# Count matrices copied from DRAM to DRAM into the chunk layouts of the last convolution, during the first attention

**Profiler page.** The page is one execution under the profiler, slowest core; times in us unless marked ns, Lnnn a source line. Parts: engine busy times, 40 slices in busy tenths (PEclk is TensorE's granted clock), DMA queues, the critical chain, the costliest instruction groups (busy, mean ns, idle before and its releaser), DMA issues. The chain is left out here.

```text
span 3741.9 us, 54085 instructions
## 1 busy us (share of the span) xinstructions
PE 3231.3 (86%) x21337; PEld 3069.4 (82%) x21337; DVE 1709.5 (46%) x3362; ACT 1163.9 (31%) x2086; POOL 542.1 (14%) x695
## 2 busy tenths in 40 slices
PE   7856886788986789993979799999999999999898
PEld 7746875687985778882976489999999999999898
DVE  6767876753323876646767612222231212311212
ACT  3352332324434322233424312223332222312122
POOL 0001000011110631102420021111112111111110
PEclk9958887797997989995989899999999999999999
DMA  2221101131122121102132223232332313122322
GB/s 81 62 40 39 43 7 23 29 97 38 29 68 94 48 50 49 39 25 91 46 99 78 58 59 84 64 91 81 82 88 58 84 50 83 50 59 74 95 57 70
DMA packets 270476, 230.53 MB, mean 62 GB/s; under 512 B 97923, under 2 KB 257609, under 8 KB 270152
## 3 DMA queue, kind: packets, MB, share of 16 engines
q1 hardware_dynamic: 157202, 160.50, 15.4%
q10 hardware_dynamic: 112950, 65.63, 6.3%
HBM read 192.13 MB, written 33.96 MB: 60 GB/s over the span
## 5 line engine op out<-in xcount | busy, mean ns | idle before, releaser
L3277 PE MATMUL psum<-p_w_hi,h_lo 128*125 128x384 f32 (+1 forms) x1680 | 533.6, 318 | 45.3 <-POOL p_w_lo L3040 32.0
L3278 PE MATMUL psum<-p_w_lo,h_hi 128*125 128x384 f32 (+1 forms) x1680 | 531.3, 316 | 0.0
L3280 PE MATMUL psum<-p_w_hi,h_hi 128*125 128x384 f32 (+1 forms) x1680 | 530.8, 316 | 0.0
L3338 PE MATMUL psum<-p_c_st,p_v_lo 125*128 125x312 f32 (+1 forms) x1800 | 511.5, 310 | 15.7 <-ACT p_c_st L3099 15.7
L2401 PE MATMUL psum<-v,g_e 125*125 125x193 f32 (+4 forms) x2320 | 429.2, 345 | 93.3 <-DVE g_e L2201 93.2
L3338 PE MATMUL psum<-p_c_st,p_v_hi 125*128 125x312 f32 (+1 forms) x1800 | 508.9, 308 | 0.0
L2401 PEld LDWEIGHTS psum<-v,g_e 125*125 125x125 f32 x2320 | 387.5, 203 | 126.4 <-DVE g_e L2201 57.2
L3099 ACT CAST p_c_st<-p_c 125x624 fp32r<-125x624 uint16 (+2 forms) x450 | 286.3, 680 | 394.6 <-DMA p_c<-c_dram 215.7
L3181 DVE TENSOR_TENSOR p_v_lo<-psum,p_v_hi 125x384 fp32r<-125x384 f32 (+1 forms) x210 | 109.2, 520 | 549.6 <-ACT p_v_hi L3115 549.5
L3277 PEld LDWEIGHTS psum<-p_w_hi,h_lo 128*125 128x125 f32 x1680 | 316.1, 188 | 50.9 <-POOL p_w_lo L3040 29.7
L3338 PEld LDWEIGHTS psum<-p_c_st,p_v_lo 125*128 125x128 f32 x1800 | 338.6, 191 | 17.8 <-ACT p_c_st L3099 17.8
(11 more groups left out here) (308 smaller groups left out, 5740.0 us busy)
## 6 DMA issues: line engine op xcount, KB each, us to landing
p_c<-c_dram ACTq DMA_DIRECT2D x45, 761.7 KB
p_w_raw<-in_L_gnn_w_rel_dram SPq DMA_DIRECT2D x96, 192.0 KB
p_c<-c_dram ACTq DMA_DIRECT2D x30, 610.4 KB
p_c<-c_dram ACTq DMA_DIRECT2D x15, 766.6 KB
p_w_raw<-in_L_gnn_W_dram SPq DMA_DIRECT2D x84, 128.0 KB
c_dram<-counts SPq DMA_DIRECT2D x15, 610.4 KB
p_scale<-inv_dram SPq DMA_DIRECT2D x54, 156.0 KB, 5.2
p_xin<-x_dram SPq DMA_DIRECT2D x50, 125.0 KB
```

Source lines behind the costliest of these rows:

```text
L3277: pe.matmul(prod, lo[:, b, cols], w_hi[:, slot, :w], start=(b == 0), stop=False)
L3278: pe.matmul(prod, hi[:, b, cols], w_lo[:, slot, :w], start=False, stop=False)
L3280: ins = pe.matmul(prod, hi[:, b, cols], w_hi[:, slot, :w], start=False, stop=end)
L3338: return pe.matmul(ps[:, 2 + u % UB, :n], v[:, b, off:off + size], counts_at[:, :n], start=start, stop=stop, skip_group_check=True)
```

**Starting point.**

- time, median of 3 runs: 3734.01 us (3733.95 to 3736.0)
- the profiled execution's own time: 3743.74 us
- its span in the profile: 3741.9 us
- busy: TensorE / VectorE / ScalarE / GpSimd: 3231.3 (86%) / 1709.5 (46%) / 1163.9 (31%) / 542.1 (14%) us
- mean granted TensorE clock: 0.919
- first attention, about: 375 to 545 us of the span
- last convolution: 2137 us to the end
- DMA queue of SyncE (q1): 157202 packets, 160.50 MB
- DMA queue of ScalarE (q10): 112950 packets, 65.63 MB

**Computes.**

```python
def gat_conv(x, src, dst, W, a_src, a_dst, bias, H, C, n):        # first layer: H=4, C=192
    h = (x @ W).reshape(n, H, C)
    s_src = (h * a_src).sum(-1)
    s_dst = (h * a_dst).sum(-1)
    e = jax.nn.leaky_relu(s_src[src] + s_dst[dst], NEG_SLOPE)
    emax = jax.ops.segment_max(e, dst, num_segments=n)
    ee = jnp.exp(e - emax[dst])
    denom = jax.ops.segment_sum(ee, dst, num_segments=n)
    alpha = ee / denom[dst]
    out = jax.ops.segment_sum(alpha[:, :, None] * h[src], dst, num_segments=n)
    return out.reshape(n, H * C) + bias
...
def rgcn_conv(h, src, dst, edge_type, w_rel, w_root, bias):       # last layer, three times
    num_nodes = h.shape[0]
    xw = jnp.einsum('nd,rde->rne', h, w_rel)
    msg = xw[edge_type, src]
    onehot = jax.nn.one_hot(edge_type, NUM_REL, dtype=h.dtype)
    count = jax.ops.segment_sum(onehot, dst, num_segments=num_nodes)
    inv = jnp.where(count > 0, 1.0 / jnp.maximum(count, 1.0), 0.0)
    msg = msg * inv[dst, edge_type][:, None]
    agg = jax.ops.segment_sum(msg, dst, num_segments=num_nodes)
    return agg + h @ w_root + bias
```

**Patch.** Two further DRAM tensors hold each count matrix once more, chunk by chunk: copy 0 in the five chunks of 250 columns, copy 1 in the four of 312 or 314, each chunk laid out so that a partition's ten blocks are contiguous (5,000 to 6,280 B). The 27 chunks (3 relations x 9) are copied from `c_dram`, DRAM to DRAM, by transfers that ScalarE issues in the first attention, one in each of the steps 0 to 26, behind that step's exponential. The loads of the last convolution read these copies instead of `c_dram`, one contiguous piece per partition, and the buffer `c16` is addressed flat. The last convolution begins its loads after all 27 copies are in.

```diff
+TURNED = [(0, 312), (312, 312), (624, 312), (936, 314)]
+NATURAL = [(c, 2 * P) for c in range(0, N, 2 * P)]
...
+        self.c_copies = [nc.dram_tensor(f"c_copy{copy}", (REL, P, NT * N), U16, kind="Internal").ap() for copy in range(2)]
         self.c_out = ctx.enter_context(nc.semaphore("c_out"))
+        self.c_copied = ctx.enter_context(nc.semaphore("c_copied"))
...
+    def flat(self, r, part):
+
+        copy, c = part
+        at, n = (NATURAL, TURNED)[copy][c]
+        start = r * P * NT * N + P * NT * at
+        return self.c_copies[copy].rearrange("r p m -> (r p m)")[start:start + P * NT * n].rearrange("(p m) -> p m", p=P)
+
+    def chunked(self, r, part):
+
+        copy, c = part
+        return self.flat(r, part).rearrange("p (b n) -> p b n", n=(NATURAL, TURNED)[copy][c][1])
+
+
+COPIES = [(r, copy, c) for copy in range(2) for r in range(REL) for c in range(len((NATURAL, TURNED)[copy]))]
...
@@ attention, ScalarE
                     if m + 1 < total:
                         exponential(m + 1)
+                    for r, copy, c in copies[m:m + 1]:
+                        at, width = (NATURAL, TURNED)[copy][c]
+                        act.dma_start(k.chunked(r, (copy, c)), k.c_dram[r][:, :, at:at + width]).then_inc(k.c_copied, 16)
                     if b == 0 and p:
                         take(p - 1)
...
@@ convolve
-        c16 = sb("c16", [P, 2, NT, span], U16) if relations else None
+        c16 = sb("c16", [P, 2, NT * span], U16) if relations else None
...
+        def counts_of(s, b0, b1):
+
+            at, n = layers[s.layer].chunks[s.c]
+            if not relations:
+                return k.ctot[:, b0:b1, at:at + n]
+            return c16[:, s.chunk % 2, b0 * n:b1 * n].rearrange("p (b n) -> p b n", n=n)
...
-                        act.dma_start(c16[:, s.chunk % 2, :, :n], layer.counts[s.r][:, :, at:at + n]).then_inc(c_in[s.chunk % 2], 16)
+                        act.dma_start(c16[:, s.chunk % 2, :NT * n],
+                                      k.flat(layer.counts[s.r], (0 if layer.natural else 1, s.c))).then_inc(
+                                          c_in[s.chunk % 2], 16)
...
-                    src = c16[:, s.chunk % 2, 2 * p:2 * p + 2, :n] if relations else k.ctot[:, 2 * p:2 * p + 2, at:at + n]
+                    src = counts_of(s, 2 * p, 2 * p + 2)
                     act.copy(c_st[:, m % CS, :, :n], src).then_inc(c_made, 1)
 
                 if relations:
                     act.wait_ge(k.inv_out, 16)
+                    act.wait_ge(k.c_copied, 16 * len(COPIES))
                     load_counts(a_steps[0])
                     load_counts(a_steps[1])
...
-                        attention(nc, k, "g0", 4, 192, v, k.parts[:, :, 0:4], rows=rows0, given=2)
+                        attention(nc, k, "g0", 4, 192, v, k.parts[:, :, 0:4], rows=rows0, given=2, copies=COPIES)
...
-            counts = [k.c_dram[r] for r in range(REL)]
+            counts = list(range(REL))
```

More of the change, by code:

```diff
@@ L1857, in attention @@
 def attention(nc, k, tag, heads, ch, v, parts, rows=None, given=0, bias=None, diag=None, slots=6, e=None, fill=(), more=None,
-              fill_x=None, ahead_in=None):
+              fill_x=None, ahead_in=None, copies=()):
     cw = min(ch, 256)
@@ L2700, in __init__ @@
         if self.natural:
-            self.chunks = [(c, min(2 * P, N - c)) for c in range(0, N, 2 * P)]
+            self.chunks = NATURAL
         else:
-            self.chunks = [(0, 312), (312, 312), (624, 312), (936, 314)]
+            self.chunks = TURNED
     def units(self, g, c):
@@ L3049, in rests @@
                         m = NT * s.chunk + b
-                        src = c16[:, s.chunk % 2, b, :n] if relations else k.ctot[:, b, at:at + n]
+                        src = counts_of(s, b, b + 1)[:, 0]
                         if m:
```

**Predicted.** TensorE was taken as the limit in the last convolution, ScalarE's copy issues as the price in the first attention: 3734 - 50 + 114 = about 3798 us, a little on top for DRAM copies, 3802 us; range 3742 to 3880.

**Outcome.** Run time went up by 1.5%.

The changed kernel takes 3789.22 us (median of 4, 3787.24 to 3794.65) beside 3735.01 us for the kernel before on the same chip: ratio 1.0151, 95% interval 1.0138 to 1.0164. It is 54 us, 1.5%, slower. One of the four executions of the kernel before took 9084.36 us, and the ratio is taken without it.

What follows compares the result with a forecast made beforehand.

Steps and rivals of the forecast that it cites:

- 114 us lost in the first attention: First attention: ScalarE held by issuing 27 copies; 26 x 8.8 = 229 us needed where the copies spanned 115 us.
- 50 us gained in the last convolution: Last convolution: TensorE's count waits end, its weight wait shortens by some 6 us, steadier clock 5 us; about 50 us.
- a few us on top: Whole kernel: a little added for copies that read and write DRAM at once, from about 3798 to 3802 us.
- ScalarE is held by its own issues until the copy before is nearly through, and that is the price: First attention: each copy issue holds ScalarE, a step lasts about 8.8 us, adding about 114 us with nothing to hide it.
- 8.8 us a copy: First attention: time per copy, from twelve stores of 1,250 short rows that held SyncE 106.12 us.
- The 12 steps behind stay as they were: First attention: the 12 steps after the copies were to take no longer than before.
- The contiguous loads end TensorE's wait for counts, 38.5 us: Last convolution: TensorE's waits for ScalarE's staging of counts, 22.8 + 15.7 = 38.5 us, were to end.
- and that is gained: Last convolution: the 38.5 us of ended count waits were counted in the gain of about 50 us.
- The start would gain 6 us, the clock 5: Last convolution: wait for weights, 21.7 us, shortened by some 6 us; steadier work keeps the granted clock up, 5 us.
- Later stages unchanged, the copies long done when needed: After the first attention: later stages stay as they were, and copies are long done when the last convolution asks.

**Why the time came out inside the forecast, with both of its terms too large.**

The forecast was a slowdown of 67 us (3802 us, range 3742 to 3880): 114 us lost in the first attention, less 50 us gained in the last convolution, and a few us on top. Measured: 54 us slower, 3789.22 us. Direction and size held; neither term did. With the copies alone the kernel lost 65.8 us, with the contiguous loads alone it gained 16.8, and the two errors, 48 and 33 us, went opposite ways. That the sum came out close is luck.

**Main cause of the slowdown: the copies' work on the DMA engines, put into a stage that passes scores through DRAM between heads.** The 27 copies read 18.75 MB and write as much (the queue's 84.38 MB less 65.63), and the DMA share of 377 to 560 us rose from 0.11 to 0.63. That stage has a chain of its own at each change of heads: SyncE stores a small row of scores, waits, loads it spread over all partitions, VectorE scores with it, ScalarE takes exponentials. SyncE could begin the first of these only when an earlier store of single scores had landed (a wait of 32.4 us, where 6.1 were before), and VectorE stood 28.93 us for the row. When the next head began, 39.1 us were lost. The stage grew from 169.1 to 237.9 us, and the kernel with the copies alone lost 65.8 us, all of it there. The Trainium skill, DMA: Bandwidth & Descriptors, Issuing engines are not separate DMA queues, says that DMAs begun by different engines run on the same 16 DMA engines and interleave; by that rule the copies meet SyncE's small transfers on the same engines whoever issues them, and the runs agree: 3790.16 us with GpSimd issuing, 3789.22 with ScalarE.

**"ScalarE is held by its own issues until the copy before is nearly through, and that is the price": the holds are seen, but they do not set the price.** Their median is 4.70 us, the longest 14.15, and ScalarE stood 71.2 us for them. But with the same copies issued by the idle GpSimd no exponential was held, and the time was the same, 3790.16 us: three waits for score rows, 44.13, 21.34 and 15.41 us, took the holds' place. The first exponentials of the second, third and fourth head came 67.3, 136.3 and 193.8 us behind the first one with the holds, and 70.2, 137.7 and 199.7 without them. The holds of the first head show no cost of their own: VectorE waited until 442.92 us for the next head's row, and without the holds that head began no sooner. With the same bytes in 125 long pieces per copy the issues took 0.70 us, and the cost was still 43 us over the kernel with the contiguous loads alone. So roughly 43 us go with the traffic and the other 28 or so of the change's 71 (54 + 17) with the 1,250 short pieces. Whether those 28 come by the holds or by the slower row loads was not separated.

**"8.8 us a copy": the size was misread.** It was read from one timeline row, twelve stores from 53.91 us on, 106.12 us. Such a row is a merged one and runs from the first start to the last end, gaps included. By itself each of these stores held SyncE 0.750 to 8.275 us, median 5.044, and the bursts of three took about 14 us each with idle time between. The copies were like that (median 4.698). An issue starts with its exponential and not behind it, so where ScalarE was held a step lasted as long as the issue: the one at 411.18 us took 4.91, and the next exponential started at 416.13. By the forecast's own sum 26 steps at 4.7 us are 122 us, 7 more than before, and the kernel would have come out at about 3691 us, faster (an estimate from these numbers). Measured were 173 us, where 116 were before: 57 more, with a wait of 22.79 us for a score row among them, which the forecast did not have. The misread price stood in for the waits that were left out.

**"The 12 steps behind stay as they were": missed.** They took 64.7 us instead of 52.7, since the last head's row was late as well (a wait of 11.14 us, where 4.03 were before).

**"The contiguous loads end TensorE's wait for counts, 38.5 us": right; "and that is gained": wrong.** The wait fell to 1.2 us. But in the last step's closing chunks VectorE adds the rows of x, which come by loads of SyncE: VectorE needs each before it can go on, only two are in the air, and they share the DMA engines with weights, stores and counts. Relieved of the counts, TensorE ran ahead of VectorE and met that chain: 20.2 us of waiting for `v_lo`, which VectorE makes behind it (0.5 before), and 16.9 us instead of 6.6 from the start of the last matmul to the end. So 30 of the 37 us came back. The longest single wait for a row, 15.69 us, began while SyncE was held 9.36 us by the issue of four weight loads ahead of the row's own. That the row loads are what TensorE met is shown by loading 16 instead of 384 columns of x on top of the contiguous loads: the wait for `v_lo` fell from 16.6 to 5.4 us, and the kernel was 17 us faster again (3698.29 against 3715.42). Whether it is their length or that only two are in the air was not separated. How much each wait is worth can't be read from its row, though: the short rows alone gave the kernel before the same 17 us, and cut its waits for counts from 38.5 to 22.5 us.

**"The start would gain 6 us, the clock 5": the first wrong, the second too small.** TensorE's wait for weights grew from 21.7 to 24.4 us. The same 9766 matmuls were busy 10.6 us less, twice what was forecast for the clock, and this is most of the 15.4 us by which the stretch shrank. Where TensorE had paused for counts, 2400 to 2740 us, the mean granted clock was 0.98 of the full 2.4 GHz; in the same work of the changed kernel, without the pauses, it was 1.00. How much of the 10.6 us the clock gave was not measured by itself.

**"Later stages unchanged, the copies long done when needed": right.** Between the two stages the profiled executions took 1591.3 and 1582.2 us, and no wait for the copies shows.

Open: why the short pieces cost more than long ones of the same bytes (DMA share 0.63 against 0.44 in 377 to 560 us) was not taken apart further. The run with GpSimd issuing changed the packets too (4,896 instead of 34,020 for the same bytes), so it does not show the issuing engine alone. No other place for the copies was tried.

**What to carry to other kernels.**

A background transfer is not free because its issuing engine has time: look for small stores and loads in that stage that something waits for, since they share the same DMA engines. Here moving the issue to an idle engine only changed the name of the wait. A wait removed is a gain only up to the next chain that ends nearly as late; ask what the bottleneck engine will meet once it runs ahead, here row loads two deep. And a merged timeline row of several instructions is a stretch, not busy time: take the length of one from the view that gives min, median and max.

**What the runs showed of the hardware.**

- The length of an issue on ScalarE's queue depends on the number of pieces: loads of a chunk took a median of 746 ns in 1,250 pieces and 257 ns in 125, and copies of 1,250 pieces held ScalarE 4.70 us at the median, those of 125 pieces 0.70 us. Two loads of 1,250 pieces in a row took 11.51 us, two of 125 pieces 0.83. The Trainium skill, Perfetto Trace Analysis, DMA Instruction — HWDGE (DVE, Sync), says that the profiled length of an issue takes in the generation of all its descriptors, after which the engine is free for its next instruction, and that a DMA engine may start before that, if more are generated than fit in the buffer; by that rule many pieces should hold the issuing engine, and the four medians agree.
- After a pause the queue takes several copies at 0.72 to 0.73 us each (444 to 484 us, seven of them and one of 3.67), and then holds again, up to 14.15 us while SyncE's row loads were under way.
- A copy issued by GpSimd kept GpSimd 0.863 us at the median, and the fifteen copies of 610 KB landed 17.3 us after their issue at the median. With them under way the DMA share was 0.97 from 377 to 420 us. The 27 copies went in 4,896 packets from GpSimd and in 34,020 from ScalarE.
